# The first two feed-forward blocks with both k products ahead of r and v, and the statistics of two tiles on ScalarE

### What does this kernel compute?

```python
x = L0_attn_in_features                      # (8, 4096, 1024), f32
x = x + 0.5 * ffn(layernorm(x))              # the change acts in here
x = x + attention(layernorm(x))              # causal, softmax((q k^T) / sqrt(1024)) v, then w_o
x = x + 0.5 * ffn(layernorm(x))

def ffn(x):
    x_prev = x shifted by one row, zeros ahead
    xr = mu_r * x + (1 - mu_r) * x_prev
    xk = mu_k * x + (1 - mu_k) * x_prev
    r = sigmoid(xr @ W_r.T)
    k = square(relu(xk @ W_k.T))
    return r * (k @ W_v.T)                   # all W are 1024 x 1024

def layernorm(x):                            # no scale, no offset
    return (x - mean(x)) / sqrt(var(x) + 1e-5)
```

### What does the change do?

k of block 1 is computed right after k of block 0 (its last column group, oc 7, comes after T7), then r and v of block 0, and only then r and v of block 1. T4 to T6 are transposed between pieces of k of block 0. The x tiles 4 to 7 are loaded without a wait for wk. The mean and variance of tiles 4 and 5 come from two passes of ScalarE (a sum by Identity with `accum_out`, then a sum of squares around the mean by Square), with the small steps between them on DVE; tiles 6 and 7 keep bn_stats on DVE, now between the xk of block 0. ScalarE copies T4 to T6 out of PSUM in place of DVE. xk and xnf of block 1 and relu of block 0 get buffers of their own, so that both blocks can be under way. The loads of wv are issued between the factors of tiles 4 to 7, and the order of the other engines follows up to block 2. The lines left out are buffers, semaphores and that later order.

```diff
         plan[key] = (bank, n, nfull[end], nfree[end], before)
 
     late = [4, 5, 6, 7, 0, 1, 2, 3]
-    for m in range(4):
-        put(("T", m), m)
+    for m, b in enumerate((6, 7, 2, 3)):
+        put(("T", m), b)
+    for oc, b in enumerate((0, 1, 4, 5, 6, 7, 2)):
+        put(("k", 0, oc), b)
+    for m in range(4, 7):
+        put(("T", m), 3)
+    put(("T", 7), 0)
+    put(("k", 0, 7), 3)
+    for oc, b in enumerate((4, 5, 6, 7, 2, 1, 0, 3)):
+        put(("k", 1, oc), b)
     for n in range(2 * NB):
         if n == NB:
             for k in range(16):
@@ -132,15 +140,13 @@
                 else:
                     put(("v", NB, i), 2 * (i % 2), 2)
             continue
-        for oc in range(8):
-            put(("k", n, oc), (6, 7, 0, 1, 2, 3, 4, 5)[oc] if n == 1 else late[oc])
+        if n >= 2:
+            for oc in range(8):
+                put(("k", n, oc), late[oc])
         if n == 0:
-            for what, m, b in (("r", 0, 4), ("r", 1, 6), ("T", 4, 0), ("T", 5, 1), ("r", 2, 2), ("T", 6, 0), ("T", 7, 1),
-                               ("r", 3, 4), ("v", 0, 6), ("v", 1, 0), ("v", 2, 2), ("v", 3, 4)):
-                if what == "T":
-                    put(("T", m), b)
-                else:
-                    put((what, n, m), b, 2)
+            for what in "rv":
+                for m in range(4):
+                    put((what, n, m), (4, 6, 0, 2)[m], 2)
         else:
...
@@ -361,7 +382,13 @@
 
     def sp_keys(e, t):
         e.wait_ge(nrm_done[1], t + 1)
-        if t // 4 == 4:
+        if t // 4 == 1:
+            wait_full(e, ("k", 1, 7))
+        elif t // 4 == 2:
+            wait_full(e, ("v", 0, 3))
+        elif t // 4 in (3, 4):
...
 
     def sp_ffn1(e):
-        for t in range(4):
-            sp_x(e, t)
-        for k in range(8):
-            e.wait_ge(wk_ld[k], 16)
-        for t in range(4, 8):
+        for t in range(8):
             sp_x(e, t)
         for k in range(6):
             e.wait_ge(wv_ld[k], 16)
...
@@ -545,26 +572,35 @@
         e.wait_ge(half_set, 1)
         for t in range(4):
             pool_rstd1(e, t)
-            for k in ((), (0, 1), (), (2, 3, 4, 5, 6, 7))[t]:
+            for k in ((0,), (1,), (), (2, 3, 4, 5, 6, 7))[t]:
                 pool_weights(e, "wk", F1["wk"], k, wk_ld[k])
         for k in range(8):
             pool_weights(e, "wr", F1["wr"], k, wr_ld[k])
-        for k in range(8):
-            pool_weights(e, "wv", F1["wv"], k, wv_ld[k])
         for t in range(4, 8):
             pool_rstd1(e, t)
+            for k in (2 * t - 8, 2 * t - 7):
+                pool_weights(e, "wv", F1["wv"], k, wv_ld[k])
+        for t in range(8, 12):
+            pool_rstd1(e, t)
         pool_add(e, 0, 0)
-        pool_rstd1(e, 8)
-        pool_rstd1(e, 9)
         pool_add(e, 0, 1)
-        pool_rstd1(e, 10)
-        pool_rstd1(e, 11)
+        pool_rstd(e, 1, 0)
         pool_add(e, 0, 2)
-        for n in range(1, NB):
+        pool_rstd(e, 1, 1)
+        pool_add(e, 0, 3)
+        pool_rstd(e, 1, 2)
+        pool_rstd(e, 1, 3)
+        pool_add(e, 1, 0)
+        pool_add(e, 1, 1)
+        pool_rstd1(e, 12)
+        pool_rstd1(e, 13)
...
-    def pe_block0(e):
+    def pe_start(e):
 
         at_bank = {}
         for c in range(LEAD):
             e.wait_ge(wk_ld[c], 16)
             e.wait_ge(xk_done, c + 1)
-            for oc in range(8):
+            for oc in range(7):
                 if c == 0:
                     at_bank[oc] = wait_bank(e, ("k", 0, oc))
                 mm_k(e, 0, oc, c, at_bank[oc][0])
+            if c % 2 == 1:
+                pe_turn(e, 4 + c // 2)
         for c in range(LEAD, 8):
             e.wait_ge(wk_ld[c], 16)
         e.wait_ge(xk_done, 8)
-        for oc in range(8):
+        for oc in range(7):
             for c in range(LEAD, 8):
                 t = mm_k(e, 0, oc, c, at_bank[oc][0])
             t.then_inc(at_bank[oc][1], 1)
+        pe_turn(e, 7)
+        b, f = wait_bank(e, ("k", 0, 7))
+        for c in range(8):
+            t = mm_k(e, 0, 7, c, b)
+        t.then_inc(f, 1)
+        for c in range(LEAD):
+            e.wait_ge(xk_done, 8 + c + 1)
+            for oc in range(8):
+                if c == 0:
+                    at_bank[oc] = wait_bank(e, ("k", 1, oc))
+                mm_k(e, 1, oc, c, at_bank[oc][0])
+        e.wait_ge(xk_done, 16)
+        for oc in range(8):
+            for c in range(LEAD, 8):
+                t = mm_k(e, 1, oc, c, at_bank[oc][0])
+            t.then_inc(at_bank[oc][1], 1)
         for c in range(8):
             e.wait_ge(wr_ld[c], 16)
-            e.wait_ge(xr_done, c + 1)
-            for m in range(2):
-                if c == 0:
-                    at_bank[m] = wait_bank(e, ("r", 0, m))
-                t = mm_r(e, 0, m, c, at_bank[m][0])
-                if c == 7:
-                    t.then_inc(at_bank[m][1], 1)
-        for m in range(2, 4):
-            pe_turn(e, 2 * m)
-            pe_turn(e, 2 * m + 1)
-            b, f = wait_bank(e, ("r", 0, m))
-            for c in range(8):
-                t = mm_r(e, 0, m, c, b)
-            t.then_inc(f, 1)
-        e.wait_ge(sq_done, 8)
-        for c in range(LEAD):
-            e.wait_ge(wv_ld[c], 16)
-            for m in range(4):
-                if c == 0:
-                    at_bank[m] = wait_bank(e, ("v", 0, m))
-                mm_v(e, 0, m, c, at_bank[m][0])
-        for c in range(LEAD, 8):
+        for m in range(4):
+            pe_r(e, 0, m)
+        for c in range(8):
             e.wait_ge(wv_ld[c], 16)
         for m in range(4):
-            for c in range(LEAD, 8):
-                t = mm_v(e, 0, m, c, at_bank[m][0])
-            t.then_inc(at_bank[m][1], 1)
+            pe_v(e, 0, m)
 
...
@@ -740,7 +773,7 @@
             t.then_inc(f, 1)
 
     def pe_ffn(e, n):
-        for oc in range(8):
+        for oc in range(8 if n > 1 else 0):
             pe_k(e, n, oc)
         for what, m in RV:
...
-    def dve_mix0(e):
+    def dve_pairs(e, n, j):
+
+        dve_diff(e, n, 2 * j, 2 * j + 2)
+        e.wait_ge(d_done, 4 * n + j + 1)
+        dve_mix(e, n, "xk", 2 * j, 2 * j + 2)
+
+    def turned(e, t):
+
+        m = t % 4
+        p, h = wait_filled(e, ("T", t))
+        return (c3(xnf_buf(t // 4), W)[:, :, PAD + 128 * m:PAD + 128 * m + 128],
+                p.bitcast(BF16).rearrange("p (c q) -> p c q", q=128), h)
+
+    def dve_turn(e, t):
+        dst, src, h = turned(e, t)
+        e.tensor_copy(dst, src).then_inc(h, 1)
+
+    def dve_edge(e, n):
+
+        if n > 0:
+            e.wait_ge(xr_done, 8 * n + 8)
+        dst = xnf_second if n == 0 else F1["xnf"]
+        e.tensor_copy(c3(dst, W)[:, :, PAD - 1:PAD], c3(xnf_buf(n), W)[:, :, W - 1:W]).then_inc(edge_done, 1)
+
+    def dve_nmean(e, t):
+        j = t - 4
+        e.wait_ge(tot_done, j + 1)
+        e.tensor_scalar(nmean[:, j:j + 1], total[:, j:j + 1], -1.0 / D, None, ALU.mult).then_inc(nmean_done, 1)
+
+    def dve_ve(e, t):
+        j = t - 4
+        e.wait_ge(spread_done, j + 1)
+        e.wait_ge(nrm_done[0], t - 3)
+        e.tensor_scalar(ve[0][:, j:j + 1], spread[:, j:j + 1], 1.0 / D, EPS, ALU.mult, ALU.add).then_inc(ve_done[0], 1)
+
+    def dve_start(e):
+        for t in range(4):
+            dve_stats1(e, t)
         for m in range(4):
             dve_turn(e, m)
         for m in range(4):
@@ -894,30 +965,31 @@
         e.wait_ge(edge_set, 1)
         e.wait_ge(mu_ld, 16)
         for j in range(4):
-            dve_diff(e, 0, 2 * j, 2 * j + 2)
-            e.wait_ge(d_done, j + 1)
-            dve_mix(e, 0, "xk", 2 * j, 2 * j + 2)
-        e.wait_ge(xk_done, 8)
+            dve_pairs(e, 0, j)
+            if j == 0:
+                dve_edge(e, 0)
+                dve_nmean(e, 4)
+            if j == 1:
+                dve_nmean(e, 5)
+                dve_ve(e, 4)
+            if j == 2:
+                dve_ve(e, 5)
+                dve_stats1(e, 6)
+            if j == 3:
+                dve_stats1(e, 7)
+        dve_turn(e, 7)
+        for t in range(4, 8):
+            wait_emptied(e, ("T", t))
+        e.wait_ge(edge_done, 1)
+        for j in range(4):
+            dve_pairs(e, 1, j)
         dve_mix(e, 0, "xr", 0, 8)
-        dve_edge(e, 0)
-
...
     def dve_ffn1(e):
-        for t in range(4):
+        dve_start(e)
+        for t in range(8, 12):
             dve_stats1(e, t)
...
@@ -1107,6 +1181,19 @@
                 wait_full(e, ("T", t - 4))
             act_norm(e, 0, t, xs[t % XS], xn1[t % 4])
 
+    def act_total(e, t):
+        j = t - 4
+        e.wait_ge(x_ld[t % XS], 16)
+        e.activation(relu_first[:, 1024 * j:1024 * j + 1024], xs[t % XS][:], AF.Identity,
+                     accum_out=total[:, j:j + 1]).then_inc(tot_done, 1)
+
+    def act_spread(e, t):
+        j = t - 4
+        e.wait_ge(nmean_done, j + 1)
+        e.wait_ge(tot_done, j + 1)
+        e.activation(relu_first[:, 1024 * j:1024 * j + 1024], xs[t % XS][:], AF.Square, bias=nmean[:, j:j + 1],
```

(171 more changed lines are left out.)

### Where does the old version spend its time?

One profiled execution on the slowest core, in us unless ns is written; L12 is line 12 of the kernel. 1 busy time (PEld: TensorE's weight loads), 2 busy tenths in 40 slices (PEclk: granted clock), 3 DMA queues, 4 the chain that ended last, 5 costly groups with the idle time before them and its releaser, 6 DMA issues.

```text
span 1456.8 us, 20342 instructions; the slowest of 8 cores (1451.0 to 1456.8 us)
## 1 busy us (share of the span) xinstructions
PE 1404.7 (96%) x6524; PEld 646.9 (44%) x6656; DVE 687.9 (47%) x1287; ACT 524.3 (36%) x852; POOL 362.7 (25%) x450
## 2 busy tenths in 40 slices
PE   5797999999999999999999999999999999999998
PEld 2343444444444444444444444444444444444443
DVE  6568888763400013433443435354566555544442
ACT  2454555555223223332232323233334433333322
POOL 4055554444400000010111111111233333223331
PEclk9999999999999999999999999999999999999999
DMA  7955665535760000443542435555596634454421
GB/s 142 208 133 141 152 167 148 151 95 127 163 116 0 0 1 8 101 104 83 119 90 69 121 85 111 127 137 116 143 194 181 216 120 122 124 146 146 146 101 73
DMA packets 205512, 172.12 MB, mean 118 GB/s; under 512 B 170448, under 2 KB 170448, under 8 KB 205408
## 3 DMA queue, kind: packets, MB, share of 16 engines
q1 hardware_dynamic: 179632, 92.05, 27.4%
q0 software_dynamic: 25312, 78.66, 20.5%
q10 hardware_dynamic: 464, 0.11, 0.0%
HBM read 92.38 MB, written 58.75 MB: 104 GB/s over the span
## 4 chain that ended last, share of the span: by engine, by line
PE 90%; DMA 4%; DVE 3%; POOL 2%; issue 2%; ACT 0%; SPq 0%; DVEq 0%; POOLq 0%; ACTq 0%
PE ps L798 15%; PE ps L817 15%; PE ps L649 14%; PE ps L642 14%; PE ps L636 13%; PE ps L774 8%; PE ps L786 8%; PE ps L761 4%; DMA wr<-wr 2%; DMA xs<-x 1%; DVE bn L858 1%; DMA S_n<-xn 1%; POOL xs L524 0%; DVE xk L886 0%; POOL rstd L508 0%
## 5 line engine op out<-in xcount | busy, mean ns | idle before, releaser
L642 PE MATMUL ps<-wr,xr 128*128 128x512 bf16 x1001 | 227.5, 381 | 12.6 <-DMA wr<-wr 7.2
L798 PE MATMUL ps<-K,Q 128*128 128x512 bf16 (+3 forms) x1133 | 231.9, 361 | 2.0 <-ACT Q L1217 0.9
L817 PE MATMUL ps<-V,pT 128*128 128x512 bf16 x1034 | 231.2, 379 | 1.1
L636 PE MATMUL ps<-xk,wk 128*128 128x512 bf16 x1004 | 225.2, 382 | 6.6 <-ACT relu L1121 2.8
L649 PE MATMUL ps<-wv,relu 128*128 128x512 bf16 x988 | 223.6, 382 | 8.2 <-DVE r L944 7.2
L1192 ACT ACTIVATE pc<-ps,nmax 128x512 bf16<-128x512 f32 (+1 forms) x144 | 93.7, 651 | 273.5 <-DVE nmax L1011 187.7
L798 PEld LDWEIGHTS ps<-K,Q 128*128 128x128 bf16 x1152 | 110.5, 98 | 123.3 <-issue 1.4
L642 PEld LDWEIGHTS ps<-wr,xr 128*128 128x128 bf16 x1024 | 99.8, 98 | 134.5 <-issue 16.5
L636 PEld LDWEIGHTS ps<-xk,wk 128*128 128x128 bf16 x1024 | 100.5, 98 | 128.4 <-issue 9.5
L817 PEld LDWEIGHTS ps<-V,pT 128*128 128x128 bf16 x1056 | 102.4, 98 | 120.8 <-issue 0.3
L649 PEld LDWEIGHTS ps<-wv,relu 128*128 128x128 bf16 x1008 | 99.0, 98 | 128.3 <-issue 11.1
(11 more groups left out here) (62 smaller groups left out, 1106.4 us busy)
## 6 DMA issues: line engine op xcount, KB each, us to landing
x<-S_x SPq DMA_DIRECT2D x64, 512.0 KB, 4.3
xs<-x SPq DMA_DIRECT2D x32, 512.0 KB, 4.8
S_x<-xs POOLq DMA_DIRECT2D x32, 512.0 KB, 3.3
S_x<-x POOLq DMA_DIRECT2D x32, 512.0 KB, 4.7
out<-x POOLq DMA_DIRECT2D x30, 512.0 KB, 3.0
S_n<-xn POOLq DMA_DIRECT2D x32, 256.0 KB, 5.9
wk<-wk POOLq DMA_DIRECT2D x16, 256.0 KB, 5.7
wr<-wr POOLq DMA_DIRECT2D x16, 256.0 KB, 10.6
```

Source lines behind the costliest of these rows:

```text
L636: return e.matmul(bank(b), c3(F["wk"], 1024)[:, c, 128 * oc:128 * oc + 128], c3(F["xk"])[:, c, :], start=(c == 0), stop=(c == 7))
L642: t = e.matmul(bank(b + h), c3(F["xr"][n % 2])[:, c, 128 * m:128 * m + 128], c3(F["wr"], 1024)[:, c, 512 * h:512 * h + 512], start=(c == 0 ...
L798: t = e.matmul(bank(p)[:, 0:w], q3[:, k, 128 * (i % 4):128 * (i % 4) + 128], K[:, c, k, 0:w], start=(k == 0), stop=(k == 7 and c < len(wid ...
L817: t = e.matmul(bank(p + h), c3(pT[g % RING], 128)[:, j, :], V[:, 4 * c + j, 512 * h:512 * h + 512], start=(a == 0 and j == 0), stop=(a == ...
```

### How long did it take before?

| | |
|---|---|
| time, median of 3 runs (lowest, highest) | 1456.03 us (1455.85, 1456.74) |
| the profiled execution | 1458.36 us |
| its span on the slowest core | 1456.8 us |
| PE busy in the span | 1404.7 us (96%) |
| DVE, ACT, POOL busy | 687.9, 524.3, 362.7 us |
| PE busy of 20 us, from 0, 20, 40, 60, 80, 100, 120 and 140 us | 4.04, 16.93, 12.78, 19.89, 16.67, 17.05, 15.61, 19.89 |
| PE clock in the same stretches | 1.00, 1.00, 0.83, 1.00, 1.00, 1.00, 0.83, 1.00 |
| share of the DMA queues busy in them | 0.60, 1.03, 1.03, 0.50, 0.63, 0.63, 0.43, 0.90 |
| GB/s in them | 139, 160, 205, 134, 149, 167, 112, 205 |

### Did it help?

Run time went down by 1.1%.

The change took the kernel from 1456.19 to 1440.72 us (medians of four runs each, 1439.1 to 1441.22 after); the ratio is 0.9891 with a 95% interval of 0.9874 to 0.9909. In the later comparisons many runs had a die at a lower clock; they are left out, and where hardly any other run was left the spans of the undisturbed cores are compared.

The account below looks back on a forecast made before the run. TensorE, 96% busy, was taken as the bound; about 22.5 us before block 2 were not work. After give-backs for turns, xk, lower clock and x loads, about 16 us should remain as gain: 1440 us, range 1433 to 1449.

Parts of the forecast that it names:

- wait for wr: TensorE before r of block 0: 7.2 us would go, as k of block 1 fills the time until wr lands at 53.75 us.
- early x loads: Loads of x tiles 4 to 7: a cost, 2 MB more on queues full from 20 to 40 us, partly delaying wk.
- wait for the gate: TensorE before block 2: 7.2 us would go, as DVE's earlier block 1 mixes let r and v find operands ready.
- wait for the relu: TensorE before block 2: 4.3 us would go, as earlier block 1 mixes let r and v find operands ready.
- lower clock behind the waits: TensorE matmuls right after a wait: 32 take 9.28 us against 7.07, 2.2 us more, plus an estimated 1.7 us for r.
- estimate of 1.7 us for the r product: The r product waiting piece by piece for wr: 1.7 us estimated as lost to lower clock.
- 3 us of waits in the turns of T4 to T7: Inside the first k product: 3 us given back while tiles 4 to 7 are normalized and turned along a chain of engines.
- 1 us ahead of the first xk of block 1: TensorE at the start of block 1's k product: 1 us of waiting given back.
- 1 to 2 us of lower clock: Give-back allowed on TensorE alongside the new waits in the turns and ahead of block 1's first xk: 1 to 2 us.
- list of waits that could go: TensorE from first k product to k of block 2: waits for wr, relu and gate, 18.7 us; about 22.5 with lower clock.

### Why the time was right and part of the reason wrong

The time was forecast as 1440 us and measured as 1440.72. The main cause is in parts of the change that its name does not mention. First, x tiles 4 to 7 are loaded without a wait for wk: that alone, in the kernel before, gave 1449.73 us, 6.1 us less than the 1455.86 beside it. Second, tiles 4 to 7 are turned and the xk and xr of block 1 (the mixes, TensorE's operands) made early, and DVE, GpSimd and ScalarE get another order through block 1: beside the early loads, and with TensorE's products in the order of before, the two gave 1442.60 us, 7.1 us less. Neither of the two gave anything without the other: with the early loads and the early turns, but both orders as before, the kernel took 1451.19 us, and with the early loads and the new engine order, but late turns, the undisturbed cores had a median span of 1447.9 us against 1446.0 with the early loads alone. With the early turns in place the engine order was worth 8.6 us (1451.19 to 1442.60). The order of the products brought the last 1.9 us, less than the spread of those runs.

- The forecast put k of block 1, ahead of r, in the place of the wait for wr and credited that order with 7.2 us. This step failed: its premise was that wr still lands at 53.75 us. With the early x loads it lands by about 46 us, and TensorE takes it piece by piece: with r put back ahead of k of block 1 the kernel took 1442.2 us and did not wait for wr at all. With the whole order of products put back it took 1442.60 us, 1.9 us more than the change; there v of block 0 waited 3.4 to 5.1 us for its weights wv, which k of block 1 covers in the change.
- The forecast counted the early x loads as a cost, 2 MB that wk has to sit out. They were a gain. The queues were 0.28 busy from 10 to 15 us before on core 0 (48 GB/s) and 1.01 after (267 GB/s), and the tiles no longer lie between wk and wr. wk did wait, its median from issue to landing on core 0 going from 8.0 to 11.1 us, but after the change TensorE stood for it on no core (the first k product waits 2.75 us for xk, as before); with the early loads alone it did on some cores, 3.1 to 4.0 us. The Trainium skill (DMA: Bandwidth & Descriptors, section "Issuing engines are not separate DMA queues") says that transfers issued by SyncE, ScalarE and GpSimd run on the same 16 engines and interleave; the traces agree: SyncE's x loads, moved earlier, slowed wk and sped up wr, both issued by GpSimd.
- The forecast let the wait for the gate (DVE's product of r and v, which empties a PSUM bank of v), 7.2 us, go because DVE's mixes for block 1 were made earlier. This step named the wrong cause. With those mixes early and the old engine order TensorE still waited 6.6 to 7.5 us on the eight cores: on core 4 DVE stood 7.14 us for the load of x tile 12, then mixed for block 2, and did the gate after that. With the change's order xk of block 2 is made first and the gate follows as soon as v is there. Early mixes are still needed: with the early loads and the new engine order but late mixes the wait for the gate went and one of 6.1 us at k of block 1 came.
- The wait for the relu (ScalarE's step that empties a PSUM bank of k), 4.3 us, went as forecast, but not because r and v found their operands ready. 3.3 us of it were r of block 1 waiting for a bank that held the last column groups of k. With tiles 4 to 7 turned early and both orders as before, ScalarE's last relu still ended 3.3 us after that k product (91.60 against 88.30 us on core 0), and r started at 88.30 without a wait, because its first two banks, as they are dealt out there, held the first column groups. What ended the other 1.0 us, in block 0, was not separated.
- The lower clock behind the waits was rightly part of the sum: before, 32 matmuls after the gate took 9.28 us where others took 7.07, and the estimate of 1.7 us for the r product fits its pieces of four matmuls, two of which took 1.86 us where others took 1.02. The Trainium skill (TensorE: Matmul & The Clock Gate, "Part 1: The HAM clock gate") says that an idle array is held at half its clock and that activity releases it; the granted clock shows that here, 0.50 (the 1.2 GHz level) on core 0 before from 120 to 125 us, after the wait for the gate began at 116.8 us, and 1.00 again from 130 us on; there the 32 matmuls took 8.82 us.
- Of what the change gives back, 3 us of waits in the turns of T4 to T7 were allowed and 1.4 measured (1.09 and 0.34); 1 us ahead of the first xk of block 1, and it was 1.05. The 1 to 2 us of lower clock came, 1.7 us, but in k of block 2, behind a wait of 1.98 us for ScalarE's sigmoid of r that was not foreseen.
- That ScalarE takes the statistics of tiles 4 and 5, the other half of the change's name, brings nothing: with them on DVE again the kernel took 1440.91 us.

The total came out because the list of waits that could go, 22.5 us with their lower clock, was right and the waits that came were few. The causes credited for all three waits were wrong or not needed, and a part counted as a cost was the first gain, so that the number fits is in part luck. What the early turns bring apart from making the engine order pay was not separated: with them, but both orders as before, the 1451.19 us are no less than the 1449.73 with the early loads alone; the wait for the relu had gone, but one for wv of 2.9 to 5.0 us had come in.

### What carries over to other kernels?

When a product waits for its weights, look first at what lies ahead of them in the DMA queues and whether the queues stood empty earlier; moving a load forward by one wait can do what a new order of products seems to do. An engine that works in order holds up TensorE with whatever stands ahead of the one step that frees a PSUM bank, here a statistic that waits for a load; follow the gate's own engine back before crediting a change on TensorE. Moving that step alone moves the wait; the operands of the next product must be made ahead of it too. With the gates of the first two tiles of block 1 alone moved ahead, in the kernel before, it took 1462.97 us, 7.1 us more. And where a product waits for a PSUM bank, see which results lie in the bank that it wants first; here 3.3 us hung on that.

### What was not expected of the hardware?

The granted clock is given as 1.00 from the start of the record, yet TensorE is slow there: the eight transposes of T0 take 1.01 us and those of T4 0.61 us, and the first 14 matmuls of k take 4.91 us where the next 14 take 3.19. The column of the clock does not show this start, so a first product has to be read from its lengths. The wait for the gate in turn was followed by 0.50 in that column.
